# Wk and Wv loaded as f32 and cast on ScalarE, rows ahead of constants, and the second norm's first rows in slot 29

### Which function is being tuned?

```python
def _rmsnorm(t, gamma):
    ms = jnp.mean(t * t, axis=-1, keepdims=True)
    return t * jax.lax.rsqrt(ms + 1e-8) * gamma

def _L0_attn_ref(x, Wq, Wk, Wv, Wo, q_gamma, k_gamma):   # H 16, KVH 4, DH 128, d 2048, s 4096
    q = _rmsnorm((x @ Wq).reshape(b, s, H, DH), q_gamma)
    k = _rmsnorm((x @ Wk).reshape(b, s, KVH, DH), k_gamma)
    v = (x @ Wv).reshape(b, s, KVH, DH)
    k, v = jnp.repeat(k, 4, axis=2), jnp.repeat(v, 4, axis=2)
    scores = jnp.einsum('bqhd,bkhd->bhqk', q, k) * DH ** (-0.5)
    scores = jnp.where(causal, scores, jnp.finfo(scores.dtype).min)
    out = jnp.einsum('bhqk,bkhd->bqhd', softmax(scores), v).reshape(b, s, H * DH)
    return out @ Wo + x

def _L0_ffn_ref(x, ...):                                  # weights rounded to fp8 e4m3
    fuse = silu((x @ gate_w) * gate_scale) * ((x @ up_w) * up_scale)
    return (fuse @ down_w) * down_scale

x = L0_attn_x                                             # (4, 4096, 2048) f32
x = x + _L0_attn_ref(_layernorm(x), ...)
x = x + _L0_ffn_ref(_layernorm(x), ...)
```

### What was edited?

Wk and Wv are no longer cast by GpSimd's DMA queue. ScalarE's queue brings them as f32 (1 MB for each of eight pieces) into space that is not yet in use, and ScalarE casts each piece with an activation between its other work. The first three rows of x are issued ahead of the constants, and VectorE works on the gammas after the fourth row. Wq is loaded once all of Wv is cast. The first two half rows of the second norm are loaded at step 8 of slot 29, and the first gate and up weights wait until four half rows are applied.

```diff
@@ -285,6 +285,9 @@
 
     wk_sb = sb("wk_sb", DC * 512, BF16, 112 * KB)
     wv_sb = sb("wv_sb", DC * 512, BF16, 128 * KB)
+
+    wkf = [sb(f"wkf{i}", 4 * 512, F32, (80 + 8 * i) * KB) for i in range(4)]
+    wvf = [sb(f"wvf{i}", 4 * 512, F32, at_kb * KB) for i, at_kb in enumerate((32, 40, 48, 186))]
     xrow = [sb(f"xrow{i}", D, F32, (144 + 8 * i) * KB) for i in range(3)]
     xn = [sb(f"xn{i}", D, BF16, (168 + 4 * i) * KB) for i in range(2)]
     ksq = [sb(f"ksq{i}", 512, BF16, (176 + i) * KB) for i in range(2)]
@@ -299,6 +302,8 @@
     x_in = [semaphore(f"x_in{i}") for i in range(3)]
     wk_in = [semaphore(f"wk_in{i}") for i in range(4)]
     wv_in = [semaphore(f"wv_in{i}") for i in range(4)]
+    a_wk = semaphore("a_wk")
+    a_wv = semaphore("a_wv")
     d_const = semaphore("d_const")
     d_gam = semaphore("d_gam")
     d_bn = semaphore("d_bn")
@@ -408,13 +413,14 @@
         @blk.sync
         def _(sp):
 
-            for ap_out, ap_in in ((gq, qg), (gk, kg), (gs_sb, gs), (us_sb, us)):
-                sp.dma_start(out=ap_out[:, :], in_=ap_in).then_inc(const_in, 16)
-            sp.dma_start(out=gqB[:, :], in_=qgr.broadcast_to([128, 128])).then_inc(const_in, 16)
-            sp.dma_start(out=gkB[:, :], in_=kgr.broadcast_to([128, 128])).then_inc(const_in, 16)
             for n in range(4 * NT):
                 u, i = divmod(n, 4)
                 r = 4 * tile_of(u) + i
+                if n == 3:
+                    for ap_out, ap_in in ((gq, qg), (gk, kg), (gs_sb, gs), (us_sb, us)):
+                        sp.dma_start(out=ap_out[:, :], in_=ap_in).then_inc(const_in, 16)
+                    sp.dma_start(out=gqB[:, :], in_=qgr.broadcast_to([128, 128])).then_inc(const_in, 16)
+                    sp.dma_start(out=gkB[:, :], in_=kgr.broadcast_to([128, 128])).then_inc(const_in, 16)
                 if n >= 3:
                     sp.wait_ge(d_apply, n - 2)
                 sp.dma_start(out=xrow[n % 3][:, :], in_=x[r * 128:(r + 1) * 128, :]).then_inc(x_in[n % 3], 16)
@@ -486,12 +492,7 @@
 
             pool.dma_start(out=ident[:, :], in_=idm).then_inc(cast_in, 16)
             pool.dma_start(out=mask[:, :], in_=msk).then_inc(cast_in, 16)
-            for j in range(4):
-                pool.dma_start(out=wk_sb[:, j * 2048:(j + 1) * 2048],
-                               in_=wk[j * 512:(j + 1) * 512, :].rearrange("(dc p) f -> p dc f", p=128)).then_inc(wk_in[j], 16)
-            for j in range(4):
-                pool.dma_start(out=wv_sb[:, j * 2048:(j + 1) * 2048],
-                               in_=wv[j * 512:(j + 1) * 512, :].rearrange("(dc p) f -> p dc f", p=128)).then_inc(wv_in[j], 16)
+            pool.wait_ge(a_wv, 4)
             for g in range(2):
                 pool.dma_start(out=wq_slice(g)[:, :],
                                in_=wq[:, g * 256:(g + 1) * 256].rearrange("(dc p) f -> p dc f", p=128)).then_inc(wq_in[g], 16)
@@ -597,6 +598,8 @@
 
                     pool.wait_ge(d_qh, NSLOT)
                     pool.wait_ge(t_ring, score_entry(29, 31) + 1)
+
+                    pool.wait_ge(d_apply2, 4)
                     gate_up(0, 0)
 
 
@@ -643,7 +646,7 @@
                     pe.wait_ge(a_v, 4 * (u - 1) + kvh + 1)
                 for dc in range(DC):
                     if u == 0 and kvh == 0 and dc % 4 == 0:
-                        pe.wait_ge(wk_in[dc // 4], 16)
+                        pe.wait_ge(a_wk, dc // 4 + 1)
                     mm = pe.matmul(KVB[kvh], wk_sb[:, dc * 512 + kvh * 128:dc * 512 + (kvh + 1) * 128],
                                    XT[u % 3][:, dc * 512:(dc + 1) * 512], start=dc == 0, stop=dc == DC - 1)
                 mm.then_inc(t_k, 1)
@@ -661,7 +664,7 @@
                 pe.wait_ge(d_khat, KVH * u + j + 1)
                 for dc in range(DC):
                     if u == 0 and j == 0 and dc % 4 == 0:
-                        pe.wait_ge(wv_in[dc // 4], 16)
+                        pe.wait_ge(a_wv, dc // 4 + 1)
                     mm = pe.matmul(KVB[j], XT[u % 3][:, dc * 512 + j * 128:dc * 512 + (j + 1) * 128],
                                    wv_sb[:, dc * 512:(dc + 1) * 512], start=dc == 0, stop=dc == DC - 1)
                 mm.then_inc(t_v, 1)
@@ -925,6 +928,9 @@
             def evacuate(n):
                 u, i = divmod(n, 4)
                 dve.wait_ge(t_tp, n + 1)
+                if n == 4:
+
+                    dve.wait_ge(a_wk, 4)
                 if u >= 3:
                     dve.wait_ge(t_v, 4 * (u - 2))
                 if u in (4, 6):
@@ -943,16 +949,15 @@
             for n in range(4):
                 apply(n)
                 stats(n + 1)
-                if n == 0:
-                    dve.wait_ge(const_in, 96)
-                    dve.tensor_tensor(gg[:, :], gq[:, :], gk[:, :], ALU.mult)
-                    dve.tensor_tensor(gqB[:, :], gqB[:, :], gkB[:, :], ALU.mult).then_inc(d_gam, 1)
-                    dve.wait_ge(d_gam, 1)
-                    dve.tensor_reduce(gmax[:, :], gqB[:, :], AX.X, ALU.max, apply_absolute_value=True).then_inc(d_gam, 1)
-                    dve.wait_ge(d_gam, 2)
-                    dve.tensor_scalar(biasC[:, :], gmax[:, :], -(128.0 ** 0.5), C_OFF, ALU.mult, ALU.add).then_inc(d_gam, 1)
-                    dve.wait_ge(d_gam, 3)
                 evacuate(n)
+            dve.wait_ge(const_in, 96)
+            dve.tensor_tensor(gg[:, :], gq[:, :], gk[:, :], ALU.mult)
+            dve.tensor_tensor(gqB[:, :], gqB[:, :], gkB[:, :], ALU.mult).then_inc(d_gam, 1)
+            dve.wait_ge(d_gam, 1)
+            dve.tensor_reduce(gmax[:, :], gqB[:, :], AX.X, ALU.max, apply_absolute_value=True).then_inc(d_gam, 1)
+            dve.wait_ge(d_gam, 2)
+            dve.tensor_scalar(biasC[:, :], gmax[:, :], -(128.0 ** 0.5), C_OFF, ALU.mult, ALU.add).then_inc(d_gam, 1)
+            dve.wait_ge(d_gam, 3)
             for u in range(NT):
                 n = 4 * u + 4
                 ahead = u + 1 < NT
@@ -1155,6 +1160,21 @@
         @blk.scalar
         def _(act):
 
+            for j in range(4):
+                act.dma_start(out=wkf[j][:, :],
+                              in_=wk[j * 512:(j + 1) * 512, :].rearrange("(dc p) f -> p dc f", p=128)).then_inc(wk_in[j], 16)
+            for j in range(4):
+                act.dma_start(out=wvf[j][:, :],
+                              in_=wv[j * 512:(j + 1) * 512, :].rearrange("(dc p) f -> p dc f", p=128)).then_inc(wv_in[j], 16)
+
+            def cast_wk(j):
+                act.wait_ge(wk_in[j], 16)
+                act.activation(out=wk_sb[:, j * 2048:(j + 1) * 2048], in_=wkf[j][:, :], func=AF.Copy).then_inc(a_wk, 1)
+
+            def cast_wv(j):
+                act.wait_ge(wv_in[j], 16)
+                act.activation(out=wv_sb[:, j * 2048:(j + 1) * 2048], in_=wvf[j][:, :], func=AF.Copy).then_inc(a_wv, 1)
+
             def std(n):
                 r = 4 * tile_of(n // 4) + n % 4
                 act.wait_ge(d_stat, n + 1)
@@ -1168,6 +1188,8 @@
             def evacuate(n):
                 u, i = divmod(n, 4)
                 act.wait_ge(t_tp, n + 1)
+                if n == 4:
+                    act.wait_ge(a_wk, 4)
                 if u >= 3:
                     act.wait_ge(t_v, 4 * (u - 2))
                 if u in (4, 6):
@@ -1198,11 +1220,14 @@
 
             std(0)
             for n in range(4):
+                cast_wk(n)
                 std(n + 1)
                 evacuate(n)
             for u in range(NT):
                 n = 4 * u + 4
                 ahead = u + 1 < NT
+                if u == 0:
+                    cast_wv(0)
                 square(u, 0)
                 if ahead:
                     std(n + 1)
@@ -1210,15 +1235,21 @@
                 key_std(u, 0)
                 if ahead:
                     evacuate(n)
+                if u == 0:
+                    cast_wv(1)
                 square(u, 2)
                 if ahead:
                     std(n + 2)
                 key_std(u, 1)
                 if ahead:
                     evacuate(n + 1)
+                if u == 0:
+                    cast_wv(2)
                 square(u, 3)
                 if ahead:
                     std(n + 3)
+                if u == 0:
+                    cast_wv(3)
                 key_std(u, 2)
                 if ahead:
                     evacuate(n + 2)
@@ -1277,7 +1308,7 @@
             def load_row(k):
                 b, h = divmod(k, 2)
                 if k == 0:
-                    act.wait_ge(t_fill, q_no(31) + 2)
+                    act.wait_ge(t_fill, q_no(30) + 2)
                 if k == 2:
 
                     act.wait_ge(d_qh, NSLOT)
@@ -1298,9 +1329,6 @@
                 k = slot_keys(g)
                 if g == 25:
                     second_std(0)
-                if g == 30:
-                    load_row(0)
-                    load_row(1)
                 for it in range(k):
                     if g < 31 and it == Q_STAT:
                         query_std(g + 1)
@@ -1308,6 +1336,9 @@
```

(3 more changed lines are left out.)

### What did one profiled run look like?

One profiled execution on the slowest core, in us unless ns is written; L12 is line 12 of the kernel. 1 busy time (PEld: TensorE's weight loads), 2 busy tenths in 40 slices (PEclk: granted clock), 3 DMA queues, 4 the chain that ended last, 5 costly groups with the idle time before them and its releaser, 6 DMA issues.

```text
span 3353.3 us, 43976 instructions; the slowest of 8 cores (3338.6 to 3353.3 us)
## 1 busy us (share of the span) xinstructions
PE 3232.5 (96%) x15558; PEld 1499.6 (45%) x15808; DVE 1148.5 (34%) x1833; ACT 1004.5 (30%) x1194; POOL 352.2 (11%) x286
## 2 busy tenths in 40 slices
PE   5999999999999988999999999999999999999999
PEld 2444444444444443444444444444444444444444
DVE  5563777777777773111211110111111111110111
ACT  2443777788888872000001000000001100000000
POOL 1000022211111101111111000000000000000000
PEclk9999999999999998999999999999999999999999
DMA  9445766622322265568656764895556655654775
GB/s 226 143 150 92 138 156 165 176 92 86 99 87 79 60 125 75 72 55 101 97 48 54 76 45 56 101 102 88 66 38 38 38 38 38 44 38 47 97 87 87
DMA packets 334500, 293.66 MB, mean 88 GB/s; under 512 B 206288, under 2 KB 284496, under 8 KB 321360
## 3 DMA queue, kind: packets, MB, share of 16 engines
q0 software_dynamic: 284320, 146.98, 44.0%
q1 hardware_dynamic: 45360, 127.08, 12.3%
q10 hardware_dynamic: 4608, 16.78, 1.8%
HBM read 483.90 MB, written 54.53 MB: 161 GB/s over the span
## 4 chain that ended last, share of the span: by engine, by line
PE 89%; DVE 3%; issue 3%; ACT 3%; DMA 2%; DVEq 0%; ACTq 0%; SPq 0%; POOLq 0%; another core or an unknown queue 0%
PE psS L860 20%; PE psS L866 20%; PE psS L892 10%; PE psS L785 6%; PE psAV L801 6%; PE psF L714 5%; PE psF L731 5%; PE psF L892 5%; PE psAV L892 5%; PE psS L665 2%; PE psS L647 2%; PE psAV L665 2%; ACT pr L1256 1%; DMA yrow<-x1d 1%; DVE bnp L912 1%
## 5 line engine op out<-in xcount | busy, mean ns | idle before, releaser
L860 PE MATMUL psS<-yT,gbuf 128*128 128x512 bf16 x3009 | 691.4, 380 | 4.7 <-DVE yT L1083 1.4
L866 PE MATMUL psS<-yT,ubuf 128*128 128x512 bf16 x3007 | 690.1, 379 | 3.4
L1256 ACT ACTIVATE pr<-psS,biasC 128x1024 bf16<-128x1024 f32 (+3 forms) x640 | 623.2, 986 | 172.8 <-PE psS L785 142.4
L1325 ACT ACTIVATE gact<-psS,gs_sb 128x512 bf16<-128x512 f32 x192 | 131.9, 687 | 1574.5 <-PE psS L860 1574.5
L860 PEld LDWEIGHTS psS<-yT,gbuf 128*128 128x128 fp8e4 x3072 | 300.8, 98 | 363.9 <-issue 5.2
L866 PEld LDWEIGHTS psS<-yT,ubuf 128*128 128x128 fp8e4 x3072 | 300.6, 98 | 362.4
L1044 DVE TENSOR_TENSOR acc<-acc,pr 128x1024 bf16<-128x1024 bf16 (+3 forms) x544 | 331.5, 609 | 117.7 <-ACT pr L1256 67.6
L785 PE MATMUL psS<-qh,khat 128*128 128x512 bf16 (+3 forms) x1260 | 337.1, 348 | 30.6 <-ACT pr L1256 26.2
L1125 DVE SCALAR_TENSOR_TENSOR fuse_lo<-psS,us_sb,gact 128x512 bf16<-128x512 f32 x128 | 96.0, 750 | 769.7 <-PE psS L866 769.7
L801 PE MATMUL psAV<-pr,vtok 128*128 128x512 bf16 (+3 forms) x1258 | 336.0, 348 | 9.9 <-DVE pr L1028 8.3
L731 PE MATMUL psF<-wos,at 128*128 128x512 bf16 x1003 | 263.7, 379 | 1.3
(11 more groups left out here) (94 smaller groups left out, 2309.1 us busy)
## 6 DMA issues: line engine op xcount, KB each, us to landing
xrow<-x SPq DMA_DIRECT2D x32, 1024.0 KB, 6.9
wqs<-wqd POOLq DMA_DIRECT2D x24, 1024.0 KB, 5.9
wos<-wod POOLq DMA_DIRECT2D x24, 1024.0 KB, 9.1
gbuf<-gw POOLq DMA_DIRECT2D x48, 512.0 KB, 12.5
ubuf<-uw POOLq DMA_DIRECT2D x48, 512.0 KB, 16.5
dbuf<-dw POOLq DMA_DIRECT2D x48, 512.0 KB, 10.7
pc<-x SPq DMA_DIRECT2D x64, 256.0 KB, 3.2
x1d<-pc SPq DMA_DIRECT2D x64, 256.0 KB, 2.7
```

The source lines that it names most:

```text
L860: mm = pe.matmul(GB[n % 2], gbuf[w].bitcast(FP8)[:, dc * 256 + sub * 128:dc * 256 + (sub + 1) * 128], yT[2 * hf + tc2][:, dc * 512:(dc + 1 ...
L866: mm = pe.matmul(UB[n % 2], ubuf[w].bitcast(FP8)[:, dc * 256 + sub * 128:dc * 256 + (sub + 1) * 128], yT[2 * hf + tc2][:, dc * 512:(dc + 1 ...
L1256: act.activation(out=pair(pr[n % 4][:, :])[:, :, c0:512], in_=pair(psS[e % 2][:, :])[:, :, c0:512], func=AF.Exp, bias=biasC[:, 0:1], scale ...
```

### How long did it take before?

| what | value |
|---|---|
| time, median of 3 | 3357.66 us (3355.2 to 3679.22) |
| the profiled execution's time | 3355.16 us |
| its span, slowest core | 3353.3 us |
| TensorE (PE) busy | 3232.5 us, 96% |
| VectorE (DVE) busy | 1148.5 us, 34% |
| ScalarE (ACT) busy | 1004.5 us, 30% |
| GpSimd (POOL) busy | 352.2 us, 11% |
| DMA moved in the first 18 us | 3.23 MB |
| 40 equal slices of the first 18 us, GB/s | 16 to 125 between 3.6 and 7.2 us, 339 to 407 in the fastest |

### What happened to the run time?

Run time stayed within half a per cent, up by 0.40%.

The kernel after takes 3367.32 us (median of 20 executions), the kernel before in the same rounds 3356.59 us. The ratio of after to before is 1.0040, with a 95% interval of 1.0022 to 1.0059: slower by 0.4%, some 13 us. Executions in which a die ran at a lower granted clock are in the medians but not in the ratios, so the ratios are what is compared. The profiled execution took 3365.2 us.

What follows compares the result with a forecast made beforehand. TensorE, busy for 96% of the span, was taken as the bound, so time could come only from its idle stretches: 3357.7 - 5.5 (start) - 4.5 (slot 30) = 3347.7 us. Predicted 3347 us, range 3340 to 3355.

Steps and rivals of the forecast that it cites:

- The failed step: Start: ScalarE's cast of 2048 elements, 2 us, fits the 3.45 us that ScalarE idles per row.
- The landing of row 0: Start: with plain f32 transfers at 330 GB/s, row 0 is there at about 9.5 us, 7.5 us less.
- The gain of 5.5 us at the start: Start: row 0 lands 7.5 us earlier; with row 3 perhaps 1 to 3 us late, the start gives 5.5 us.
- The casts: Start: 2 us per ScalarE cast of 2048 elements; the four Wv casts may cost 1 us.
- The later load of Wq: After the start: costs nothing, as queries begin after eight tiles.
- Slot 30: Second norm: gate and up transfers slow the yrow load to 14.2 us; holding them back gains 4.5 us.
- The slot-31 wait: Next slot, near the Wo reload: the load of 12.8 us stays, perhaps worse.
- The rival: Start gains nothing, slot 31 stalls by more than slot 30 gains: 3362 us; no chance of its own given.

Runs made afterwards that it cites:

- second part of the change alone: Kernel before plus two half rows loaded at step 8 of slot 29 and first gate and up weights held until four half rows are applied; ratio 0.9990.

### Why was the prediction wrong?

The prediction was 3347 us, 3340 to 3355, and a gain of 10 us. The kernel became slower by 0.4%, 3367.32 against 3356.59 us.

**The main cause: ScalarE stands in its own DMA issues at the start.** The prediction priced ScalarE's casts and took the eight new issues ahead of its first work as free. They were not. On the slowest core the fourth 1 MB transfer of Wk took 14.00 us to issue and those of Wv 2.46 to 6.41 us each, so the first rstd, whose row had landed at 9.86 us, came at 33.78 us. As means over the cores, row 0 landed 7.4 us earlier than before, ScalarE's first work came 13.1 us later, and the first key matmul came at 56.0 us instead of 43.9. Of these 12.1 us, 9.7 were left at the first query. With the changes to the start alone the ratio to the kernel before was 1.0031 (1.0013 to 1.0048). With the same bytes and casts, but ScalarE's issues spread between its work, it was 0.9997 (0.9981 to 1.0013), and the first key matmul came 9.3 us earlier than in the changed kernel. Issued by GpSimd instead, the transfers gave a first key matmul 10.7 us earlier. The failed step is the one that lets ScalarE's new work fit the 3.45 us that the engine idles per row. It counted the casts and put the eight issues, which stand in the same instruction stream, at nothing without a reason; they took 31 us. Which limit the fourth issue ran into no run shows.

**The landing of row 0 was right.** About 9.5 us was forecast, 9.86 us measured.

**The gain of 5.5 us at the start was not there even without the block.** The prediction had 330 GB/s bring Wk and four rows in 25 us, with row 3 at most 1 to 3 us late for the chain, and looked at the time a cast takes, not at the time it waits for its piece. The second is what failed. With the issues spread, the transfers moved 280 GB/s from 2 to 20 us and 286 GB/s from 20 to 40 us on the slowest core, but a piece of Wk issued at 22.38 us was cast only at 39.55 us, with 11.28 us of ScalarE idling for it. The rstd behind that cast had been ready to run for 8.9 us, while its row had been waited for by 0.74 us only. With GpSimd as issuer a row was late too: row 3 was worked on from 36.56 us, after 6.97 us of waiting. Both gave a first key matmul at 45 to 47 us, no earlier than the 43.9 us of the casting transfers. Casts placed behind the rstds were not tried. In the Trainium skill, DMA: Bandwidth & Descriptors says under "Issuing engines are not separate DMA queues" that transfers issued by several engines run on the same 16 DMA engines and interleave. By that sentence another issuer would not save the rows from the f32 bytes, and the trace agrees, with those 6.97 us. The same section calls the issue time "usually small relative to the DMA itself"; 14.00 us of issue, where the pieces of Wk took 19.1 to 30.2 us to land, differs, and the measurement decides.

**The casts were sized well.** 2 us each and 1 us of cost for Wv were forecast; they took 1.9 us, and TensorE waited 1.4 us for one of them. The later load of Wq cost nothing, as forecast: no matmul waited for it.

**Slot 30: the mechanism and size were right, but not where the gain ends up.** The prediction held that gate and up transfers slow a half row's load there and that holding them back gains 4.5 us; from first query to first gate matmul the kernel needed 4.6 us less (962.9 against 967.5). With the earlier half rows but without the hold of gate and up, the wait in slot 30 stayed at 9.47 to 13.90 us, so the hold is needed; the hold without the earlier rows was not run. The slot-31 wait stayed and grew (12.84 to 16.93 us on the slowest cores), which the prediction had allowed for: it stays, perhaps worse.

**A term was missing: the feed-forward stage became 8.2 us longer** (2064.5 against 2056.3). Gate and up weights land 4 to 6 us later there, and at the end of its first half seven of eight cores wait 4.6 to 10.5 us for up weights, 6.4 us as a mean over all eight. The second part of the change alone shows both sides: 4.0 us won in the attention stage, 6.7 lost after it, and a ratio of 0.9990 (0.9969 to 1.0011). All four kernels profiled with gate and up held back took 2062.8 to 2064.5 us for the feed-forward stage, all three without it 2056.3 to 2058.6. What goes with the wait is how close the two cores of a pair enter the stage. In the kernel before, the even cores took 968.9 to 973.6 us from first query to first gate matmul and the odd ones 962.4 to 965.9, which left pairs 7.3 to 11.4 us apart; in the changed kernel, with gate and up held back, they are within 5 us of each other. Over seven kernels, a core waited in 18 of 19 pairs less than 6 us apart and in none of 9 pairs further apart. Most of the close pairs are in kernels with the hold, but in the two kernels without it that have close pairs, exactly those pairs have late up weights (18.0 to 22.2 us in the median, against 13.9 to 15.0 us for the others). That the distance is the cause was not tried by itself, and what the two cores share is open: in the 33 us up to the end of its wait, the slowest core moved 66 GB/s, where it moved over 280 GB/s at the start.

**The rival was half right.** The prediction's way to the slower side was f32 weights taking the rows' bandwidth and slot 31 stalling; it named 3362 us. The start indeed gained nothing, even without the blocked issues, but slot 31 did not stall by more than slot 30 gained. The loss came from the issues, which this way does not name, so that 3362 us lies nearer to the outcome is luck.

### What carries over to other kernels?

A DMA issue is an instruction in the issuer's stream: before large transfers are put ahead of an engine's first work, read how long the issues take with others in flight, and put each one behind work that is on the path. Do the same with work that waits for a transfer: a cast of 1.9 us held an rstd up for 8.9 us. When a wait is removed that held some cores more than others, look for the next shared stage: in these runs, where two cores arrived together their transfers landed later, and the gain was given back. Read the gain stage by stage, from first to last matmul on every core, since in the second part alone a gain of 4.0 us and a loss of 6.7 us left a total that shows neither.

### What did the runs show that was not expected?

- On the slowest core ScalarE's queue took three transfers of 1 MB (512 rows of 2 KB each) in 0.47 to 0.53 us apiece; the fourth issue stood 14.00 us and the later ones 2.46 to 6.41 us. Spread out, the same issues took 0.37 to about 0.5 us.
- Small transfers issued early can still land late: with GpSimd issuing the f32 transfers, the 128 KB mask, issued at 2.25 us on the same queue ahead of them, took 14.3 us to land and let the first transposes start only at 16.66 us. In the kernel before it took 4.2 to 6.0 us.
- In the feed-forward stage the same 512 KB casting transfers of gate weights took 13.4 or 17.5 us in the median on the slowest core, in kernels with the same code in that stage.
